# A graph layer on eight cores: node layers of the last two batches in one group

## The diff under test

The groups (6,) and (7,) become one group (6, 7), and it is now the last. While batch 7's edges are computed there are no node steps of batch 6 in TensorE's and ScalarE's lists. Behind the edge products each step of the last group is made for two batches: 256 columns in the node layers, two output products, two squares, two columns of roots, two scalings and one store of 64 KB. The two results of the last group lie in different banks: batch 6's in the ring, batch 7's in the node bank.

```diff
-GROUPS = ((0, 1), (2, 3), (4, 5), (6,), (7,))
+GROUPS = ((0, 1), (2, 3), (4, 5), (6, 7))
...
-        def dev_ps(g):
-            if g == LAST:
-                return z_of(ALL)[:, HALF, 0:2 * F]
-            return node_bank[:, 2 * N:2 * N + 2 * F]
+        def dev_ps(g, k):
+
+            if g == LAST and k == 0:
+                return z_of(ALL)[:, HALF, 0:F]
+            return node_bank[:, 2 * N + k * F:2 * N + (k + 1) * F]
...
                         for step, at in enumerate(DVE_NORM):
-                            if b in ends and ends[b] < LAST - 1 and at == 2 * t + half:
+                            if b in ends and at == 2 * t + half:
                                 norm(ends[b], step)
-            for g in (LAST - 1, LAST):
-                for step in range(NORM):
-                    norm(g, step)
+            for step in range(NORM):
+                norm(LAST, step)
...
-                    elif g < LAST:
+                    else:
                         pe.wait_ge(norm_step, NORM * g)
-                    else:
+                    if g == LAST:
                         pe.wait_ge(z_free, freed(ALL - Z_RING, 1))
                         for k, b in enumerate(GROUPS[g]):
                             out_x_product(g, k, b)
```

More of the change, by code:

```diff
@@ L335, in root @@
                 for k in range(size):
-                    ins = nc.scalar.activation(squares[:, k, :], dev_ps(g)[:, k * F:(k + 1) * F], ACT.Square,
+                    ins = nc.scalar.activation(squares[:, k, :], dev_ps(g, k), ACT.Square,
                                                accum_out=total[:, k:k + 1])
@@ L452, in norm @@
                     for k in range(size):
-                        ins = nc.vector.tensor_scalar(y_out[:, g % 2, k, :], dev_ps(g)[:, k * F:(k + 1) * F],
+                        ins = nc.vector.tensor_scalar(y_out[:, g % 2, k, :], dev_ps(g, k),
                                                       rstd[:, k:k + 1], None, ALU.mult)
@@ L523, in out_x_product @@
             def out_x_product(g, k, b):
-                nc.tensor.matmul(dev_ps(g)[:, k * F:(k + 1) * F], x_sb[:, b, :], w_out_x, start=True, stop=False)
+                nc.tensor.matmul(dev_ps(g, k), x_sb[:, b, :], w_out_x, start=True, stop=False)
             def node_product(g, layer):
@@ L557, in node_product @@
                             out_x_product(g, k, b)
-                        mm = nc.tensor.matmul(dev_ps(g)[:, k * F:(k + 1) * F], node2[:, k * N:(k + 1) * N], w_out_h, start=False, stop=True)
+                        mm = nc.tensor.matmul(dev_ps(g, k), node2[:, k * N:(k + 1) * N], w_out_h, start=False, stop=True)
                     mm.then_inc(node_mm, 1)
```

## The program it belongs to

```python
e_in = concat([x_i, x_j])                        # every pair of nodes
node2edge = relu(e_in @ W_e1 + b_e1)             # split into v_i + u_j
edge2edge = relu(node2edge @ W_e2 + b_e2)        # 128 x 128 edges, 128 hidden
out = einsum('bij,bijh->bjh', adj, edge2edge)    # sum of the edges of each node
out = relu(out @ W_n1 + b_n1)                    # node layer 1
out = relu(out @ W_n2 + b_n2)                    # node layer 2
out = concat([x, out]) @ W_out + b_out
x = layernorm(x + out)
```

## Where the time went without the edit

| | |
|---|---|
| time, median of 3 runs | 258.0 us (257.42 to 258.58) |
| profiled execution: time, span of its slowest core | 257.16 us, 255.4 us |
| spans of the eight cores | 252.6 to 255.4 us |
| busy: TensorE, VectorE, ScalarE, GpSimd | 95%, 94%, 91%, 87% of the span |
| chain that ended last, by engine | TensorE 57%, VectorE 25%, DMA 14% |
| VectorE's last edge operation ends | 248.62 us |
| last group: layer 1, layer 2, output product start | 248.66, 249.92, 251.17 us |
| last write of the output tile ends | 253.47 us |

### One profiled run, no edit

The page is one execution under the profiler, slowest core; times in us unless marked ns, Lnnn a source line. Parts: engine busy times, 40 slices in busy tenths (PEclk is TensorE's granted clock), DMA queues, the critical chain, the costliest instruction groups (busy, mean ns, idle before and its releaser), DMA issues.

```text
span 255.4 us, 3824 instructions; the slowest of 8 cores (252.6 to 255.4 us)
## 1 busy us (share of the span) xinstructions
PE 243.4 (95%) x601; PEld 109.3 (43%) x601; DVE 240.6 (94%) x1367; ACT 232.2 (91%) x917; POOL 222.3 (87%) x67
## 2 busy tenths in 40 slices
PE   5999999999999999999999999999999999999943
PEld 2444533444435454343435454443434445444421
DVE  3997969998999999999999999999999999999992
ACT  5899999999999999898989999898989999899922
POOL 2999999999999999999998999999998999991000
PEclk9999999999999999999999999999999999999985
DMA  4999999999999999999999999999999999940000
GB/s 121 318 314 271 322 283 308 290 304 314 307 314 313 307 308 311 325 320 328 300 308 316 323 291 320 278 308 305 309 307 305 275 311 349 330 139 7 3 0 10
DMA packets 11587, 68.78 MB, mean 269 GB/s; under 512 B 2279, under 2 KB 2665, under 8 KB 3882
## 3 DMA queue, kind: packets, MB, share of 16 engines
q1 hardware_dynamic: 11562, 68.53, 87.4%
HBM read 68.26 MB, written 0.26 MB: 268 GB/s over the span
## 4 chain that ended last, share of the span: by engine, by line
PE 57%; DVE 25%; DMA 14%; SPq 2%; issue 1%; ACT 1%
PE z_ps L514 53%; DVE z_ps L416 18%; DMA adj_wide<-adj_t 13%; DVE prod L425 5%; SPq L234 1%; DMA first_pack<-pack 1%; PE node_bank L489 1%; DVE y_out L453 1%; PE node_bank L545 1%; PE node_bank L541 1%; PE node_bank L549 1%; DVE std L442 0%; PE act_bank L549 0%; PE act_bank L545 0%; PE act_bank L477 0%
## 5 line engine op out<-in xcount | busy, mean ns | idle before, releaser
L514 PE MATMUL z_ps<-y_ring,edge_sb 128*128 128x512 f32 x510 | 229.2, 601 | 2.4 <-ACT y_ring L272 1.3
L259 POOL TENSOR_TENSOR y_ring<-vu 128x2048 f32<-128x2048 f32 x56 | 200.4, 3607 | 3.7 <-PE z_ps L514 2.8
L416 DVE SCALAR_TENSOR_TENSOR z_ps<-z_ps,neg_b_e,adj_wide 128x128 f32<-128x128 f32 x632 | 175.9, 354 | 2.3 <-DMA adj_wide<-adj_t 2.2
L514 PEld LDWEIGHTS z_ps<-y_ring,edge_sb 128*128 128x128 f32 x510 | 94.4, 191 | 125.4 <-issue 80.0
L290 ACT ACTIVATE y_ring<-y_ring 128x2048 f32<-128x2048 f32 x62 | 122.2, 2034 | 0.7 <-POOL y_ring L259 0.7
L298 ACT ACTIVATE prod<-prod 128x128 f32<-128x128 f32 x392 | 106.7, 392 | 9.9 <-DVE prod L425 9.8
L416 DVE DVE_READ_ACCUMULATOR z_ps<-z_ps,neg_b_e,adj_wide 128x1 f32 x632 | 89.5, 142 | 0.0
L298 ACT ACTIVATION_READ_ACCUMULATOR prod<-prod 128x1 f32 x392 | 88.0, 254 | 0.0
L425 DVE SCALAR_TENSOR_TENSOR prod<-z_ps,neg_b_e,adj_wide 128x1024 f32<-128x1024 f32 x49 | 62.7, 1280 | 2.9 <-DMA adj_wide<-adj_t 2.4
L259 POOL TENSOR_TENSOR y_ring<-first_vu 128x2048 f32<-128x2048 f32 x6 | 21.4, 3608 | 4.3 <-ACT first_vu L345 4.3
L389 DVE TENSOR_SCALAR y_ring<-act_bank,first_vu 128x128 f32<-128x128 f32 x16 | 4.2, 344 | 3.5 <-ACT first_vu L345 3.5
(11 more groups left out here) (62 smaller groups left out, 43.6 us busy)
## 6 DMA issues: line engine op xcount, KB each, us to landing
adj_wide<-adj_t SPq DMA_DIRECT2D x60, 1024.0 KB, 33.4
adj_wide<-adj_first SPq DMA_DIRECT2D x8, 512.0 KB, 10.9
adj_nat<-adj_n SPq DMA_DIRECT2D x1, 512.0 KB, 33.9
x_sb<-x_ones SPq DMA_DIRECT2D x1, 260.0 KB
out<-y_out SPq DMA_DIRECT2D x3, 64.0 KB, 31.7
node_sb<-node_pack SPq DMA_DIRECT2D x1, 161.0 KB, 23.0
first_pack<-pack SPq DMA_DIRECT2D x1, 97.5 KB
edge_sb<-edge_pack SPq DMA_DIRECT2D x1, 64.5 KB, 2.0
```

The lines of the kernel that those rows point to most:

```text
L259: nc.gpsimd.tensor_tensor(y, each_v, each_u, ALU.add).then_inc(y_sum, 1)
L416: ins = nc.vector.scalar_tensor_tensor(out=e, in0=e, scalar=neg_b_e2[:], in1=adj_of(tile)[:, n, :], op0=ALU.max, op1=ALU.mult, accum_out=a ...
L514: nc.tensor.matmul(rows(z), w_e2, rows(y), start=True, stop=True).then_inc(z_ready, 1)
```

## On the chip

Change in run time: +1.4%.

| | before | after |
|---|---|---|
| time, median of 4 runs | 258.18 us (257.42 to 258.58) | 262.37 us (260.88 to 265.05) |
| ratio, 95% interval | | 1.0139 [1.0093, 1.0185] |
| profiled execution: time, span of its slowest core | 257.16 us, 255.4 us | 262.62 us, 260.0 us |
| spans of its eight cores, mean | 253.7 us | 257.1 us |
| VectorE's last edge operation ends, over the cores | 245.9 to 248.6 us | 246.0 to 251.7 us |

What follows compares the result with a forecast made beforehand. VectorE was taken to set the last batch's end, with a serial tail behind it; 0.6 + 0.5 + 0.22 + 0.2 + 0.11 + 0.15 + 0.05 = 1.8 us more gave 259.8 us, range 258.8 to 260.6.

Steps and rivals of the forecast that it cites:

- the sum for the tail: Serial work behind VectorE's last edge operation, where batch 6 doubles each step at half the clock: 1.8 us added.
- the start of the tail: VectorE's last edge operation, given at 248.62 us; the forecast added time only behind it.
- No gain from the loop: Last batch's loop: VectorE, busy 5.00 of 5.00 us, loses nothing when batch 6's node work leaves, so no gain.
- The tail grows: Behind the last edge operation: all that the change adds lies there, 1.8 us; slower by over 0.5%, chance 0.72.
- two layers' products: Node-layer products in the tail, 256 columns for 128: 0.3 us more on each layer, 0.6 us together.
- second output product: Output product in the tail, four passes instead of two: about 0.5 us more on 0.70.
- two relus: ScalarE relus in the tail, 256 columns instead of 128: about 0.11 us more each, 0.22 together.
- second square: One more square in the tail for the second batch: about 0.2 us.
- std, output rows: Std step in the tail, 0.11 us more, and the second output row block, about 0.15 us.
- store: Final store at the end of the tail, 64 KB instead of 32: some 0.05 us more.
- with two passes, and the second's weight load better hidden under a longer first: Each layer's product in the tail: about 0.21 us more per pass at half clock, yet only 0.3 us per layer.
- The way to the other side, better overlap: Tail's four products and second square cost only 0.5 us, loop pauses shrink: near 258.5 us; within 0.5%, chance 0.24.

## Review

### Why the prediction was half right

The prediction was 259.8 us, at most 260.6, and the first measurement 262.37 us, 4.2 us above the kernel before. What the change itself costs is the longer serial end, shown on every core: 2.02 us more up to the last write and 0.28 us more for the store, in the mean of the eight cores, and 2.17 us in the mean span of all cores when the changed kernel was run again. The other 2 us of the first measurement are a later end of the edge operations, which the change did not lengthen. Two steps of the prediction failed: the sum for the tail came out 0.5 us too small, and the start of the tail was taken as fixed.

**No gain from the loop: right.** The prediction said that VectorE sets the end of the last batch, so that TensorE and ScalarE work taken out of it is worth nothing. The last batch took 28.93 us before and 28.92 us after, and the last 54.2 us of the edge work were the same on all cores, with batch 6's node work and without it. A kernel with that work left out altogether, and the tail of one batch, took 1.0003 [0.9964, 1.0042] of the time before.

**The tail grows: right, and the main cause.** Batch 6's node layers had cost nothing while they ran beside batch 7's edge operations. Now they stand behind them, serially, with nothing left to overlap. On a core at the lower clock the tail from the first layer's product to the last write grew from 4.81 to 6.83 us. With that work also left in the last batch, its results unused, and the long tail kept, nothing came back: 1.0125 [1.0085, 1.0165] of the time before.

**The size of the tail: too small, 1.8 for 2.3 us.** Term by term, in us (each term on cores at the lower clock, the store in the mean of the cores):

| term | forecast | measured | from |
|---|---|---|---|
| two layers' products | 0.60 | 0.86 | 0.81 to 1.24 each |
| second output product | 0.50 | 0.43 | 0.70 to 0.69 + 0.44 |
| two relus | 0.22 | 0.20 | 0.38 to 0.48 each |
| second square | 0.20 | 0.21 | 0.20 to 0.41 |
| std, output rows | 0.26 | 0.31 | 0.23 to 0.35, and 0.19 behind the 0.28 |
| store | 0.05 | 0.28 | 1.88 to 2.16 after the last write |

The step that failed in the sum is "with two passes, and the second's weight load better hidden under a longer first, I put 0.3 us on each". No time was saved that way: with 128 columns the second pass started about 0.4 us after the first and with 256 about 0.6 us after it, so each pass brings its whole 0.21 us and a layer costs 0.43 us more. The other term that was too small is the store, 0.28 us where 0.05 was put. At most about 0.15 us of it goes with the size: in the kernel in which batch 6's output is not written and only batch 7's 32 KB are stored at the end, the span already ended 2.00 us after the last write. What the rest is, is open.

The Trainium skill (TensorE: Matmul & The Clock Gate, "Wait — 56ns, not 53.3ns?") puts back-to-back matmuls N / 1.2 GHz apart while the array is cold and about N / 2.4 GHz apart when it is warm. The trace agrees in the ratio (128 more columns cost 0.21 us a pass at the lower clock and 0.106 at the full one), but each is about twice the page's figure for 128 columns (106.7 and 55.6 ns); these are passes of fp32 products, of which that section does not speak.

**The range: too narrow above.** It ended at 260.6 us, and the first measurement was 262.37. The prediction added its sum to the median of before as if the start of the tail were fixed; this step failed too, and it is the larger part of the miss. The time is that of the last of eight cores, and the last edge operation ended at 245.9 to 248.6 us on the cores of one execution before and at 246.0 to 251.7 us on those of one after; on the slowest core it came 3.1 us later. The late cores are those whose VectorE waited for adjacency transfers in the first 70 us (5.7 us on the 260.0 us core, none on one of 254.9 us), and the kernel before, run against itself, showed the same (5.8 us on a core of 257.4 us, none on one of 252.4 us). Over the 64 cores of eight profiles the edge operations ended 0.94 us later for each us waited (correlation 0.92). Measured once more, the changed kernel took 259.75 us beside 257.91, ratio 1.0083 [1.0045, 1.0121]. Over all cores the mean span went from 253.75 to 255.92 us, by 2.17 us, which the tail and the store account for. The ratio of the first measurement, 1.0139, lies above this because its edge operations ended later; why they did in that measurement is open. The executions behind its ratio have mean spans of 256.5 to 257.1 us, those of the repeat 255.3 to 256.9 us, so it was at the upper end of what the same kernel does or beyond it. That the repeat fell within 0.1 us of the predicted 259.8 us is in part luck: the tail was sized 0.5 us too small. That late transfers make the scatter is read from the waits and was not shown by an experiment: halving the bytes of the later transfers did not remove the waits.

**The way to the other side, better overlap: did not come.** The second output product stands in the chain behind the first with 0.44 us, and the second square adds 0.21; with the two layers' products that is 1.5 us, where this way had 0.5.

### What to carry to other kernels

Here work that hid beside the engine that sets the end was free, and the same work behind that engine's last instruction cost 2.0 us, though each of its steps was shared with a batch that had to be made there anyway. Making the last two groups into one saves instructions where they cost nothing and lengthens nearly every step of the serial end; of the two sizes tried, the smaller last group is the better. With a time that is the last of several cores, compare the mean span over all cores and the pieces of the tail beside it: four runs showed 4.2 us, the accounts and nine more executions 2.2 us.

### What the runs showed of the hardware

The first product of the tail was granted the full clock on some cores and the lower one on others, after the same idle time of TensorE (3.54 us in the kernel before, 3.13 us in the changed one): in the kernel before the product took 0.50 us on three cores and 0.81 us on five. So a piece of the same tail differs by 0.3 us from core to core, and by 0.5 us with 256 columns (0.71 against 1.24).

The end of the span came 1.8 to 1.9 us after the last write with a store of 32 KB and 2.1 to 2.2 us after it with 64 KB; in the kernel that stored batch 7's 32 KB alone at the end it came after 2.0 us. The size is thus at most part of the 0.28 us.

At about 300 GB/s from 10 to 70 us, the same transfers of the kernel before made VectorE wait between 0 and 5.8 us, depending on the core and the execution. The Trainium skill (HBM Reference, "Specifications (TRN2)") says that two cores share the bandwidth of one memory domain. No run here shows whether a neighbour is what makes a transfer late.

Transfers that fill 64 partitions with half the bytes moved 205 GB/s with the 16 DMA engines busy throughout (share 1.02, 66 to 110 us); those that fill 128 moved 311 to 317 GB/s at a share of 1.00 to 1.01. So half the bytes took about three quarters of the time.
